# The second expert bias added by VectorE instead of TensorE, and the row weights applied by ScalarE

### Which function is being tuned?

```python
h = jnp.einsum('ecd,td->tec', dense_1_w, xf) + dense_1_b[None]
h = swiglu(h)                                    # 512 hidden columns
y = jnp.einsum('edf,tef->ted', dense_2_w, h) + dense_2_b[None]
y_sel = jnp.take_along_axis(y, sel[:, :, None], axis=1)
out = jnp.einsum('tkd,tk->td', y_sel, weights)   # two experts per token
```

### What does the change do?

The two-row bias matmul of the down projection is gone, and with it its operands and their preparation. Once the last expert weights are split, a DMA writes the biases of all experts to every partition of the staging buffer (1 MB). `results` now scales the PSUM tile and adds the expert's bias in one VectorE instruction, with the expert number loaded into a VectorE register, and writes a raw result. A new ScalarE step, `weighted`, multiplies it by the row's weight; in the loop it stands for tile c-2 between the high half of the columns of tile c+1 and the activations of tile c. `scatter` runs one tile later.

```diff
@@ -45,7 +45,7 @@
 CPS = NCH // NSEQ
 EARLY, AHEAD = 6, 17
 KNOWN = 5
-SETUP, ROUTE_A, ROUTE_B, PLAN, WSTEPS = 16, 12, 5, 29, 6
+SETUP, ROUTE_A, ROUTE_B, PLAN, WSTEPS = 12, 12, 5, 29, 6
 
 
 CF = {}
@@ -111,8 +111,6 @@
         nws = sb("nws", [P, NH])
         gws = sb("gws", [P, KD, E])
         b1s = sb("b1s", [P, E * 2 * FJ])
-        b2s = sb("b2s", [2, E * D], F16)
-        ones2 = sb("ones2", [2, P], F16)
         cfs = sb("cfs", [P, CFN])
         chs = sb("chs", [P, 3 * P], F16)
         xs = sb("xs", [P, 2, C, D])
...
@@ -244,8 +242,13 @@
 
             return flat((ots, dd)[i.par]).bitcast(F16)[:, 0:2 * FJ * i.rows].rearrange("p (a q t) -> p a q t", a=2, t=i.rows)
 
+        def raw_of(i):
+            return flat(vv)[:, (2 + i.par) * SR * D:(3 + i.par) * SR * D].rearrange("p (s d) -> p s d", d=D)
+
         def y_of(i):
             return flat(vv)[:, i.par * SR * D:(i.par + 1) * SR * D].rearrange("p (s d) -> p s d", d=D)
+
+        b2all = wst[:].rearrange("p a w -> p (a w)")
 
         block = ctx.enter_context(nc.Block())
 
@@ -299,8 +302,6 @@
             sp.dma_start(nws[:], norm_w).then_inc(S["wo_in"], 16)
             sp.dma_start(gws[:], gate_w).then_inc(S["small_in"], 16)
             sp.dma_start(b1s[:], b1).then_inc(S["small_in"], 16)
-            for p in range(2):
-                sp.dma_start(vv[p:p + 1].rearrange("p a c d -> p (a c d)"), b2).then_inc(S["small_in"], 16)
             sp.dma_start(pads[:], pad).then_inc(S["pads_in"], 16)
             sp.dma_start(xr[:], x_v[:, 0:C]).then_inc(S["xr_in"], 16)
 
@@ -367,6 +368,8 @@
             for c in range(5, NSEQ):
                 one(0, c)
 
+            sp.wait_ge(S["we_low"], NCH)
+            sp.dma_start(b2all, b2.broadcast_to((P, E * D))).then_inc(S["bias_in"], 16)
             early_rows(range(4, EARLY))
             sp.wait_ge(S["plan_done"], 1)
             for e in range(E):
@@ -556,7 +559,7 @@
 
             pe.wait_ge(S["const_in"], 32)
             one(0, -2)
-            pe.wait_ge(S["small_in"], 64)
+            pe.wait_ge(S["small_in"], 32)
             pe.wait_ge(S["split_low"], 1)
             one(0, -1)
             pe.wait_ge(S["setup"], SETUP)
@@ -590,14 +593,14 @@
             def down(i, e):
 
                 pe.wait_ge(S["h_ready"], i.upto(4))
-                wait(pe, "y_ready", i.upto_parts(1, 2))
+                wait(pe, "bias_done", i.upto_parts(1, 2))
                 for s in range(i.parts):
                     o = bank(6 + i.par)[:, s * D:(s + 1) * D]
-                    pe.matmul(o, ones2[0:2, :], b2s[0:2, bass.ds(e * D, D)], start=True, stop=False)
                     for j in range(FJ):
                         for a, c in ((0, 0), (1, 0), (0, 1)):
                             rhs = wes[:, c, bass.ds(e * (FJ * D) + (W1COLS + j * D), D)]
-                            mm = pe.matmul(o, hhl(i)[:, a, j, s * P:(s + 1) * P], rhs, start=False, stop=j == FJ - 1 and (a, c) == (0, 1))
+                            mm = pe.matmul(o, hhl(i)[:, a, j, s * P:(s + 1) * P], rhs, start=j == 0 and (a, c) == (0, 0),
+                                           stop=j == FJ - 1 and (a, c) == (0, 1))
                 mm.then_inc(S["g2_done"], 1)
 
             def expert(i):
@@ -780,8 +783,16 @@
                                    bias=b1s[:, bass.ds(e * 2 * FJ + (FJ + q), 1)],
                                    scale=SH / (ALPHA * SX * SW)).then_inc(S["sv_ready"], 1)
 
+            def weighted(z):
+                act.wait_ge(S["w_ready"], z.upto(WSTEPS))
+                wait(act, "added", z.upto_parts(16, 2))
+                for s in range(z.parts):
+                    act.wait_ge(S["bias_done"], z.upto_parts(1) - (z.parts - 1 - s))
+                    act.activation(y_of(z)[:, s], raw_of(z)[:, s], ACT.Copy, scale=wrow[:, z.slot, 1, s:s + 1]).then_inc(S["y_ready"], 1)
+
             def tile(j, c):
                 columns_high(Tile(j, c + 1))
+                weighted(Tile(j, c - 2))
                 gated(Tile(j, c))
 
             def bridge():
@@ -809,7 +820,9 @@
                 for c in range(3, EARLY):
                     if c + 1 < EARLY:
                         columns_high(early[c + 1])
+                    weighted(early[c - 3])
                     gated(early[c])
+                weighted(early[EARLY - 3])
                 act.wait_ge(S["plan_done"], PLAN)
                 columns_high(early[EARLY])
 
@@ -818,7 +831,10 @@
             pipelined(act, 7, 30, tile, 4)
             for c in range(31, NT - 1):
                 tile(0, c)
+            weighted(Tile(0, NT - 3))
             gated(Tile(0, NT - 1))
+            weighted(Tile(0, NT - 2))
+            weighted(Tile(0, NT - 1))
 
 
         @block.vector
@@ -1030,7 +1046,6 @@
             step, k = chain("setup", None, 0)
             step(dve.memset(resets[:], 0.0), hold=False)
             step(dve.memset(at[HALF:P, :, :, 0:HALF], 0.0), hold=False)
-            step(dve.memset(ones2[:], SW), hold=False)
             step(dve.memset(starts(dd), 0.0))
             one(0, -3)
             wp_high, wp_low = (wp[:, a].rearrange("p q k d -> p (q k d)") for a in range(2))
@@ -1041,7 +1056,7 @@
                 .then_inc(S["split_low"], 1)
             one(0, -2)
             dve.wait_ge(S["const_in"], 32)
-            dve.wait_ge(S["small_in"], 64)
+            dve.wait_ge(S["small_in"], 32)
             dve.wait_ge(S["wo_in"], 32)
             step(dve.tensor_copy(cnt[:], const("base")), hold=False)
             for h in range(NH):
@@ -1049,12 +1064,6 @@
             b1v = b1s[:].rearrange("p (e g j) -> p e g j", g=2, j=FJ)
             step(dve.tensor_scalar(b1v[:, :, 0], b1v[:, :, 0], ALPHA, None, ALU.mult), hold=False)
             step(dve.tensor_scalar(b1v[:, :, 1], b1v[:, :, 1], 1.0, SH / ALPHA, ALU.add, ALU.mult), hold=False)
-            b2v = flat(vv)[0:2, :]
-            step(dve.tensor_scalar(b2v, b2v, SH, None, ALU.mult))
-            step(dve.tensor_copy(b2s[:], b2v))
-
-            step(dve.scalar_tensor_tensor(out=b2s[:], in0=b2s[:], scalar=cfs[0:2, CF["low"][0]:CF["low"][1]], in1=b2v,
-                                          op0=ALU.mult, op1=ALU.add), hold=False)
             low = const("tile")[:, 0:NT - NW]
             step(dve.tensor_scalar(pair[:, 0], low, 0.5, None, ALU.mult), hold=False)
             step(dve.tensor_scalar(blocks_i[:, 0:NT - NW], low, 1.0, None, ALU.add))
@@ -1132,12 +1141,12 @@
                 dve.tensor_tensor(lo, h, hi, ALU.subtract).then_inc(S["h_ready"], 1)
 
             def results(z):
+                e = dve.value_load(etab[0:1, bass.ds(z.n, 1)], min_val=0, max_val=E - 1)
+                wait(dve, "y_ready", z.upto_parts(1, 2))
                 dve.wait_ge(S["g2_done"], z.upto(1))
-                dve.wait_ge(S["w_ready"], z.upto(WSTEPS))
-                wait(dve, "added", z.upto_parts(16, 2))
                 for s in range(z.parts):
-                    dve.tensor_scalar(y_of(z)[:, s], bank(6 + z.par)[:, s * D:(s + 1) * D], wrow[:, z.slot, 1, s:s + 1],
-                                      1 / (SH * SW), ALU.mult, ALU.mult).then_inc(S["y_ready"], 1)
+                    dve.scalar_tensor_tensor(out=raw_of(z)[:, s], in0=bank(6 + z.par)[:, s * D:(s + 1) * D], scalar=1 / (SH * SW),
+                                             in1=b2all[:, bass.ds(e * D, D)], op0=ALU.mult, op1=ALU.add).then_inc(S["bias_done"], 1)
 
             def tile(j, c, t=True):
                 if t:
@@ -1163,6 +1172,7 @@
                 columns_low(early[2])
                 hidden(early[1])
                 route_a(b)
+                dve.wait_ge(S["bias_in"], 16)
                 results(early[0])
                 columns_low(early[3])
                 route_b(b)
@@ -1288,7 +1298,7 @@
 
             def tile(j, c):
                 row_weights(Tile(j, c))
-                scatter(Tile(j, c - 1))
+                scatter(Tile(j, c - 2))
 
             def bridge():
 
@@ -1307,15 +1317,14 @@
                 row_weights(early[0])
                 row_weights(early[1])
                 tokens(b)
-                scatter(early[0])
                 row_weights(early[2])
                 routed(b)
                 for c in range(C):
                     dispatch(b, c)
-                scatter(early[1])
                 for c in range(3, EARLY):
+                    scatter(early[c - 3])
                     row_weights(early[c])
-                    scatter(early[c - 1])
+                scatter(early[EARLY - 3])
                 pool.wait_ge(S["plan_done"], PLAN)
                 pool.wait_ge(S["x2_out"], 16 * NSEQ)
 
@@ -1324,6 +1333,7 @@
             pipelined(pool, 7, 30, tile, 4)
             for c in range(31, NT):
                 tile(0, c)
+            scatter(Tile(0, NT - 2))
             scatter(Tile(0, NT - 1))
 
 
```

(2 more changed lines are left out.)

### Where does the old version spend its time?

The page is one execution under the profiler, slowest core; times in us unless marked ns, Lnnn a source line. Parts: engine busy times, 40 slices in busy tenths (PEclk is TensorE's granted clock), DMA queues, the critical chain, the costliest instruction groups (busy, mean ns, idle before and its releaser), DMA issues.

```text
span 621.9 us, 15273 instructions
## 1 busy us (share of the span) xinstructions
PE 552.9 (89%) x4441; PEld 451.8 (73%) x4442; DVE 428.9 (69%) x834; ACT 301.6 (48%) x629; POOL 399.6 (64%) x493
## 2 busy tenths in 40 slices
PE   1769889899889896898998999999999999999882
PEld 0347587778677785887887888888888888887661
DVE  4878898989899998375875655665566556556332
ACT  2535567575657573283544445444544444443430
POOL 2312526676758684557886877777778777877542
PEclk9889999898989888698999999999999999999997
DMA  8200616263534252533564443334334433434221
GB/s 268 76 2 1 203 29 211 65 214 99 184 118 154 85 171 72 201 112 96 154 140 70 69 71 60 52 58 68 60 44 66 64 61 46 58 45 57 37 26 18
DMA packets 43053, 57.31 MB, mean 92 GB/s; under 512 B 4227, under 2 KB 37507, under 8 KB 43011
## 3 DMA queue, kind: packets, MB, share of 16 engines
q1 hardware_dynamic: 29716, 38.96, 20.9%
q0 software_dynamic: 13296, 17.83, 17.5%
HBM read 32.10 MB, written 24.68 MB: 91 GB/s over the span
## 4 chain that ended last, share of the span: by engine, by line
PE 54%; DVE 22%; POOL 11%; issue 8%; ACT 2%; DMA 1%; POOLq 0%; DVEq 0%; ACTq 0%; SPq 0%
PE ps L586 27%; PE ps L600 13%; DVE ff L873 6%; POOL dispatched_rows L1211 3%; PE ps L408 3%; DVE st L828 3%; PE ps L573 2%; PE ps L596 2%; DVE ff L841 2%; POOL wes L1227 2%; DVE xr L955 1%; POOL out L1286 1%; DVE wes L946 1%; POOL pw L1200 1%; DVE qq L862 1%
## 5 line engine op out<-in xcount | busy, mean ns | idle before, releaser
L586 PE MATMUL ps<-xT,wes 128*128 128x256 f16 (+1 forms) x1872 | 201.4, 264 | 2.7 <-DVE xT L1117 1.6
L586 PEld LDWEIGHTS ps<-xT,wes 128*128 x1872 | 172.7, 98 | 26.5 <-issue 4.6
L1286 POOL DMA_INDIRECT out<-vv,toks x71 | 117.8, 1659 | 69.9 <-DVE vv L1139 46.6
L1211 POOL DMA_INDIRECT dispatched_rows<-rows,dest x64 | 76.9, 1201 | 22.0 <-issue 18.5
L769 ACT ACTIVATE xT<-ps 128x512 f16<-128x512 f32 (+1 forms) x39 | 21.7, 558 | 100.8 <-PE ps L573 100.8
L408 PE MATMUL ps<-xT,wp 128*128 128x512 f16 x192 | 50.0, 416 | 13.0 <-DVE xT L857 7.7
L777 ACT ACTIVATE kk<-ps,b1s 128x256 f32<-128x256 f32 (+1 forms) x80 | 36.2, 452 | 44.6 <-PE ps L586 40.6
L1125 DVE TENSOR_SCALAR ff<-ff 128x1024 f32<-128x1024 f32 (+1 forms) x20 | 12.8, 641 | 62.2 <-ACT ff L779 62.2
L600 PE MATMUL ps<-wes,ots 128*128 x432 | 54.9, 278 | 0.0
L1125 DVE TENSOR_SCALAR at<-at 128x1024 f32<-128x1024 f32 (+1 forms) x19 | 12.6, 664 | 60.9 <-ACT at L779 60.8
L777 ACT ACTIVATE qq<-ps,b1s 128x256 f32<-128x256 f32 (+1 forms) x76 | 34.7, 457 | 39.9 <-PE ps L586 38.7
(11 more groups left out here) (167 smaller groups left out, 1123.5 us busy)
## 6 DMA issues: line engine op xcount, KB each, us to landing
wst<-we SPq DMA_DIRECT2D x24, 512.0 KB, 4.3
qt<-dispatched_rows SPq DMA_DIRECT2D x32, 260.0 KB, 2.8
xs<-x SPq DMA_DIRECT2D x8, 512.0 KB, 4.5
xr<-x SPq DMA_DIRECT2D x8, 512.0 KB, 5.3
out<-xr SPq DMA_DIRECT2D x8, 512.0 KB, 3.2
dispatched_rows<-pads SPq DMA_DIRECT2D x9, 260.0 KB
out<-vv,toks POOLq DMA_INDIRECT x71, 3.9
dispatched_rows<-rows,dest POOLq DMA_INDIRECT x64, 3.5
```

The source lines that it names most:

```text
L586: mm = pe.matmul(bank(j)[:, g * RT:g * RT + i.rows], lhs, xTm(i)[:, 2 * c + k, :], start=n == 0, stop=n == len(terms) - 1)
L1211: pool.indirect_dma_start(rows_dram, bass.IndirectOffsetOnAxis(ap=dest[:, z.par, i, c_:c_ + 1], axis=0), rows_i[:, z.par, c_, :], None).th ...
L1286: pool.indirect_dma_start(out, bass.IndirectOffsetOnAxis(ap=toks[:, z.slot, s:s + 1], axis=0), y_of(z)[:, s], None, compute_op=ALU.add).th ...
```

### How fast was the old version?

| | us |
|---|---|
| median of 3 runs | 623.52 (619.32 to 624.67) |
| the profiled execution | 623.71 |
| its span in the trace | 621.9 |
| TensorE matmul busy | 552.9 (89%) |
| VectorE busy | 428.9 (69%) |
| ScalarE busy | 301.6 (48%) |
| GpSimd busy | 399.6 (64%) |

### What did the forecast say?

TensorE bounded the kernel before; after, a ring of ScalarE and VectorE at 8.5 us a tile. Savings of 11.6 and about 4 us, less about 1 us lost, gave 14.5 us off, 609 us; forecast 608 us, between 600 and 619.

### Faster or slower?

The kernel now needs 0.82% less time.

| | before | after |
|---|---|---|
| median, us (20 runs each) | 624.65 (619.32 to 629.37) | 619.10 (614.24 to 624.76) |
| ratio after to before | | 0.9918 (95%: 0.9894 to 0.9941) |
| span of the profiled execution, us | 621.9 | 618.7 |
| TensorE matmul busy, us | 552.9 | 538.8 |
| ScalarE busy, us | 301.6 | 320.1 |

The change saves 5.5 us, 0.8%. TensorE's work fell by 14.1 us, so most of what was taken off TensorE didn't come off the time. The ratio is taken over the runs in the faster of two states in which executions of a kernel are found.

The account below looks back on a forecast made before the run.

Parts of the forecast that it names:

- the ring: Loop, ScalarE and VectorE waiting for each other: 8.2 us plus uncovered register load, 8.5 us a tile; slower if 9.3 us.
- 11.6 us off the full tiles: Loop: some 27 full tiles, each 0.43 us shorter at a period of 8.5 us, give 11.6 us.
- about 4 us off the early and the half tiles: Early tiles and the seven half tiles: they add about 4 us to the saving.
- 1 us lost at the end: Last rows: about 1 us lost, since ScalarE's pass stands between VectorE and the last scatter.
- the switch to and from the two-row weights: TensorE's down projection: perhaps 0.11 us per bias matmul beyond its own 0.21 us; without both a tile falls to 8.30 us.
- ScalarE's register load left uncovered: ScalarE, behind the weighting: the load of the expert can expose up to about 1 us a tile; taken as 0.3.
- TensorE alone sets the pace from 300 to 600 us: Kernel before, about 300 to 600 us: only TensorE limits the time, at 8.93 us a tile.

### Why was the prediction wrong: the ring was seen, a clash on its path wasn't?

The main cause of the small gain is an ordering on ScalarE. The weighting of tile c-2 stands ahead of the activations of tile c and waits for VectorE's bias addition; that stands behind the hidden stage of tile c-1, which waits for the activations of tile c-1. This closes a ring of 8.5 us, in many tiles 8.9 to 9.0 us, that replaces TensorE as the limit of a loop whose tile took 8.93 us before. With the weighting put behind the activations, and nothing else changed, the kernel took 607.37 instead of 619.10 us, and TensorE ran through at 8.30 us a tile.

The prediction saw this ring and priced it at 8.5 us. What it didn't see is a clash on the ring: in many turns GpSimd's copy of the row numbers stood beside VectorE's first hidden instruction, which then took 1.1 instead of 0.7 us. Its sum was 11.6 us off the full tiles, about 4 us off the early and the half tiles, and 1 us lost at the end. The profiled executions show these stages (us, from the start of one tile's up projection to that of another; a full tile has 256 rows, a half tile 128):

| kernel | ninth tile starts | 24 full tiles | seven half tiles, to the start of the last |
|---|---|---|---|
| before | 346.1 | 213.9 | 42.0 |
| after | 346.2 | 209.2 | 42.7 |
| after, GpSimd's copy held back | 345.9 | 204.5 | 43.5 |
| after, weighting behind the activations | 345.3 | 198.7 | 40.6 |
| after, register load ahead of the weighting | 339.2 | 198.7 | 41.1 |
| before, bias matmul taken out | 346.5 | 198.7 | 40.8 |

Point by point:

- *Removing the bias matmul shortens a tile from 8.93 to 8.30 us, if the switch to and from the two-row weights costs 0.11 us as well.* Right in size: the kernel before without its bias matmul, and without the bias, ran at 8.30 us a tile and took 605.87 us against 624.65 us. That the switch is what costs the 0.11 us isn't shown; no run changed the weight rows alone.
- *The ring runs at 8.5 us, 8.2 us plus 0.3 us of ScalarE's register load left uncovered.* Right for a turn in which nothing is lengthened: 3.87 us for the hidden stage, 0.45 us to the weighting, 0.91 us for it, 0.24 us idle over the load, 3.03 us for the activations. With the load ahead of the weighting the turn fell to 8.17 us and the kernel to 605.31 us.
- *So the full tiles take 8.5 us and save 0.43 us each, 11.6 us for 27 of them.* This step failed first. The 24 full tiles from the ninth on saved 4.7 us (213.9 to 209.2), where 0.43 us each would be 10.3 us. I took VectorE's hidden stage at its price in the kernel before, where its first instruction had 0.7 us. In the changed kernel it took 1.1 us in 13 of 21 tiles, since GpSimd's copy of the row numbers then started half a microsecond into it; inside the ring 0.4 us of it is 0.4 us of the tile. With that copy held back until the instruction was done, it took 0.7 us in every full tile, the tiles 8.5 to 8.6 us, and the 24 tiles saved 9.4 us; the kernel took 616.25 us. In the kernel before one such instruction took 0.92 us, at 415.02 us, but TensorE did not wait for it and the tile stayed at 8.93 us. With the bias matmul merely taken out 16 were long, and the tile stayed at 8.30 us.
- *The early tiles and the seven half tiles add about 4 us.* This failed too. At the start of the ninth tile's up projection the changed kernel was 0.1 us behind (346.22 against 346.10 us), and over the half tiles it lost 0.7 us. The kernel before without its bias matmul was 0.4 us behind at the ninth tile and gained 1.2 us over the half tiles, so even TensorE's part alone gave little there. The premise that TensorE alone sets the pace from 300 to 600 us fails at both ends: before, GpSimd's dispatches, row weights and scatters are on the chain of waits up to 328 us, and in each half tile TensorE is idle for 0.65 us or more in "issue", time in which it waits for nothing that the profile shows. After, the ring's instructions are on that chain in the first three half tiles, and TensorE with such idle time in the rest. The start of the ninth tile also moves from one execution to another: with the register load ahead it was 339.2 us, where the granted clock from 250 to 275 us was 0.88, against 0.80 before and 0.66 after. So a gain of some us in the early tiles is neither shown nor ruled out.
- *The last rows lose about 1 us.* About right. The chain of waits at the end, after:

```profile
605.78 0.44 DVE vv L1148
...
606.33 0.52 ACT vv L791
606.85 0.27 issue
607.11 3.64 DMA out<-vv,toks
```

  Before, the DMA started 0.76 us after the start of VectorE's result (609.32 and 610.08 us); after, 1.33 us. The last up projection started 3.9 us earlier than before, the span ended 3.2 us earlier, so 0.7 us were lost.

So the forecast of 608 us, 1 us under its own sum, was 11 us too low. In the two profiled executions 4.8 us of what is missing lie in the clash, which no link of the ring was priced for, and another 4.8 us in the early and the half tiles, where 0.8 us were lost and not 4 us gained. The rest is small: 24 tiles and not 27, and turns of up to 8.6 us without a clash. The share of the full tiles is firm, as their time repeats (198.7 us in three kernels); that of the early tiles isn't, and these two executions lie 3.0 us apart where the medians lie 5.5 us apart.

On why the copy lengthens the instruction, the Trainium skill, "SBUF — State Buffer", section "Who interferes with whom", says that a VectorE `tensor_scalar` in a two-port mode and a GpSimd instruction contend for one shared pair of SBUF ports, and that whichever issues first holds it while the other is blocked. The trace agrees that the pair interferes: the copy's absence beside the instruction takes the 0.4 us away. On who holds the ports first it says something, if not all. Where the recorded start of the copy lay 0.25 to 0.56 us into the instruction (30 full tiles of the kernels before, after, and before without its bias matmul), the instruction ended 0.56 to 0.59 us after that start, as if its 0.69 us had been held back until shortly before it. Where the copy started 0.02 to 0.12 us into it, nothing was added, as the same sum would have it. And where GpSimd's indirect DMA had started 0.40 us or less ahead of the instruction, the copy came 0.11 us or more after the instruction's end. Both orders fit the rule of the first if the copy takes the ports some time before its recorded start; when it takes them, and whether the VectorE instruction ran in such a mode, isn't in the trace and stays open.

### What carries over to other kernels?

When work moves from a busy engine to idle ones, don't compare busy shares: walk the new waits through each engine's order and add up every closed loop, since two engines at 50 to 70% can set the pace when each waits for the other in every turn. Price each link by the longest duration that the trace shows for it, not by the usual one, because a clash that slack hid before counts in full on a ring; here even the longest of before, 0.92 us, was short of the 1.1 us that came. Price the stages ahead of and behind the loop from their own chain of waits, and not at the loop's rate. And the cure may cost nothing: the same instructions in another order on one engine took 11.7 us off.

### What did the runs show of the hardware that was not expected?

- A two-row matmul among 128-row ones cost 0.31 us (a tile went from 8.93 to 8.30 us without its two), where its neighbours of the same output width take 0.11 us each (2.62 us for 24).
- A ScalarE register load behind an activation left 0.24 us of idle time, and moving it ahead of a waiting instruction shortened the turn by 0.36 us, from 8.53 to 8.17 us.
- A 0.69 us VectorE instruction became 0.83 to 1.13 us when a 128x2 copy on GpSimd started 0.25 to 0.56 us into it: it ended 0.56 to 0.59 us after the copy's recorded start, so the later the copy came, the longer it grew. A copy that started 0.02 to 0.12 us into it added nothing.
